# ScalarE, not VectorE, copies the transposed probabilities out of PSUM in an attention kernel

## The chip, the cores and the metric

The kernel runs on the 8 NeuronCores of one Trainium2 chip. Every core runs the same program on two of the sixteen sequences and needs nothing from the other cores. The metric is the device time in microseconds of the slowest core. Five engines matter: TensorE (PE in the profile: matmuls and transposes, always into PSUM), VectorE (DVE), ScalarE (ACT), GpSimd (POOL) and SyncE (SP, which issues every DMA). Each engine executes its own instructions strictly in the order written, and they meet only at semaphores.

## The reference

```python
x = L0_attn_x                                        # (16, 2048, 1024) float32
x = x + layernorm(attention(layernorm(x), WQ, WK, WV))
x = x + layernorm(ffn(layernorm(x), w_int8, weight_scale, bias))
# attention: q, k, v = x @ W.T; scores = q @ k.T / 32; causal mask; softmax; @ v
# ffn: rms norm; round to 8 bits by the row's largest |x|; @ (w_int8 * weight_scale).T + bias
```

The sequence has 2048 rows, so causal attention works on 16 blocks of 128 rows; the block at place t has t+1 blocks of keys and values to its left, itself included.

## The kernel before, in words

Products that need float32 accuracy are made of bfloat16 pairs: a value is its high half plus a low half, and high x high, high x low and low x high are added in PSUM. So an ordinary product is three matmuls.

A short opening builds weights. Then, for each of the two sequences, a first stage normalizes the rows and makes keys and values (`kg`, `value`; `kgh`/`kgl`, `vh`/`vl`), and a second stage runs attention and the feed-forward layer on 16 query blocks. The change touches the second stage alone. Its loop variable i counts query blocks, in the order `TAU`, which alternates a short and a long block: 7, 15, 0, 14, 1, 13, 2, 12, 3, 11, 4, 10, 5, 9, 6, 8. Turn i does the scores of block i+1, the attention of block i, the feed-forward layer of block i-1 and the last layer norm of block i-2.

Three counts set the shape of a turn. K (`n_pieces(i + 1)`) is the number of score pieces of up to 512 keys of the next block. P (`len(blocks(i))`) is the number of groups of up to four key blocks in which the probabilities of the present block are transposed. With the order of `TAU`:

- Even i: the present block is short (P is 1 or 2) and the next is long: K is 4 in turns 0, 2, 4 and 6, and 3 in turns 8, 10, 12 and 14.
- Odd i: the present block is long and the next is short. In turns 1, 3, 5 and 7 P is 4 and K is 1; in turns 9, 11 and 13 P is 3 and K is 2; in turn 15 P is 3 and K is 0.

**TensorE** in a turn (loop of `pe()`): all score pieces but the last; the transposes of the first two groups of probabilities (`p_transpose`, line 553, into one of two PSUM banks `tp`); the last score piece; where `ff_late` says so, half a feed-forward product that was left over; then `attend(p)`, the product of group p with the values (lines 568 to 570, which begin only when group p has been copied to `ptb`), with the transposes of group p+1 before `attend(p)`; ahead of the last `attend`, the transposes of the quantized rows `qn` (`q_transpose`, line 579); then the feed-forward products (`dense`, line 589).

**ScalarE** in a turn (loop of `act()`): `stat_1` (a small inverse square root for block i-1, lines 666 and 669); `exponent` of block i+1 where K is 1 or 2 (line 711, waits for `row_max`); `stat_3` (lines 668, 669, waits for `ep_bs`); `finish` of block i-2 (inverse square root on the variance from `ep_d`, then, when `ep_e` has made the offset, a pass over 128x1024 into `yy`, line 727); `exponent` where K is 3 or more; `p_hi`, the high half of the probabilities (line 720).

**VectorE** in a turn (loop of `dve()`): `ep_a` and `ep_b` (statistics and scaled residual of block i-1; line 926 needs the rows `xc` that SyncE loads); then, where K is 3 or more: `ep_bs`, `score_out` 0, `ep_c` (the quantized rows `qn`, lines 946 to 959), `score_out` 1, `ep_d` (lines 975 to 982), `score_out` 2 where K is 4, the copies of the first two groups (`pt_out`, line 902), `ep_e` (lines 987 and 989, waits for ScalarE's inverse square root), the last `score_out` (line 881) and `row_max` (line 889). Where K is less: `score_out` and `row_max` with the copies of groups 0 and 1 among them (behind `row_max` where K is 1, ahead of the last piece where K is 2), `ep_bs`, `ep_d`, the copy of group 2, `ep_e`, `ep_c`, the copy of group 3. Both end with `qt_out` (line 966) and `p_lo` (line 895).

**GpSimd** adds `yy` to `xc` (line 463) when line 727 is done; **SyncE** then stores the block and loads the `xc` rows of a later block into the same buffer. There is no planner: every order is written out by hand in these loops.

Of the kernel before, what the change touches and what calls it, by code (L numbers as in the profile page):

```python
# [32 lines left out]
def build_nc(NSEQ, S):  # L33
    NCH = S // 128
# [20 lines left out]
    T, V, SC, G, SY = nc.tensor, nc.vector, nc.scalar, nc.gpsimd, nc.sync  # L55
# [121 lines left out]
    def blocks(i):  # L177

        nb = TAU[i] + 1
        return [list(range(b, min(b + 4, nb))) for b in range(0, nb, 4)]  # L180
# [59 lines left out]
    bank, before = {}, {}  # L240
# [15 lines left out]
    def wait_full(eng, *key):  # L256
        eng.wait_ge(full[bank[key]], before[key] + 1)
# [397 lines left out]
    def act():  # L655
# [46 lines left out]
        def stat_3(s, i):  # L702
            t, b = s * NCH + i, 32 + 32 * (i % 2)
            SC.wait_ge(v_s3, t + 1)
            rsqrt(col(b + 14), col(b + 13)).then_inc(a_s3, 1)

        def exponent(s, i):
            b = 32 + 32 * (i % 2)
            r = row[i % 2][:, 0:128 * (TAU[i] + 1)]
            SC.wait_ge(v_max, s * NCH + i + 1)  # L710
            SC.activation(r, r, AF.Exp, bias=col(b + 4), accum_out=col(b + 5)).then_inc(a_exp, 1)
# [10 lines left out]
        def finish(s, i):  # L722
            t, b = s * NCH + i, 32 + 32 * (i % 2)
            SC.wait_ge(v_s4, t + 1)
            rsqrt(col(b + 22), col(b + 21), 1e-5).then_inc(a_s4, 1)
            SC.wait_ge(v_nb, t + 1)
            SC.activation(yy, yy, AF.Identity, bias=col(b + 23),  # L727
                          scale=col(b + 22)).then_inc(a_z, 1)


        def w_hi(d, k):
            SC.wait_ge(w_in[2 * (d % 2) + k], 16 * (d // 2 + 1))
# [27 lines left out]
        for s in range(NSEQ):  # L760
            for c in range(4 if s else 0):
                norm(s, 0, c)
                lt_out_hi(s, 0, c)
            for g in range(NG):
                for e in range(EC):
                    key = ("KG", s, g, e)
                    wait_full(SC, *key)
                    SC.copy(kgh[:, e * S + g * 512:e * S + g * 512 + 512],  # L768
                            PS[bank[key]]).then_inc(a_kg, 1)
                    if g + 1 < NG:  # L770
                        if e in (1, 5):
                            norm(s, g + 1, e // 4)
                        if e in (3, 7):
                            lt_out_hi(s, g + 1, e // 4)
                for h in range(2):
                    if g + 1 < NG:
                        norm(s, g + 1, 2 + h)
                    if s == 0 and g == 0 and h == 0:
                        SC.wait_ge(hs_out[0], 16)
                        SC.wait_ge(hs_out[1], 16)  # L780
                        SC.wait_ge(vs_out[0], 16 * EC)
                        SC.wait_ge(vs_out[1], 16 * EC)
                        SC.wait_ge(fs_out, 16 * EC)
                    for c in range(4):
                        key = ("V", s, g, h, c)
                        wait_full(SC, *key)
                        o = (4 * g + c) * E + h * 512
                        SC.copy(vh[:, o:o + 512], PS[bank[key]]).then_inc(a_v, 1)  # L788
                    if g + 1 < NG:
                        lt_out_hi(s, g + 1, 2 + h)  # L790
            for i in range(-1, NCH + 2):
                K = n_pieces(i + 1)
                if 0 <= i - 1 < NCH:
                    stat_1(s, i - 1)
                if 0 < K < 3:
                    exponent(s, i + 1)
                if 0 <= i - 1 < NCH:
                    stat_3(s, i - 1)
                if 0 <= i - 2 < NCH:
                    finish(s, i - 2)  # L800
                if K >= 3:
                    exponent(s, i + 1)
                if K:
                    p_hi(s, i + 1)


    def dve():
# [84 lines left out]
        def p_lo(s, i):  # L892
# [1 line left out]
            V.wait_ge(a_ph, s * NCH + i + 1)  # L894
            V.tensor_tensor(pl[:, 0:nk], row[i % 2][:, 0:nk], ph[:, 0:nk],
                            ALU.subtract).then_inc(v_pl, 1)

        def pt_out(s, i, p):
            key = ("PT", s, i, p)
            nb = len(blocks(i)[p])  # L900
            wait_full(V, *key)
            V.tensor_copy(ptb[p % 2][:, :, 0:nb],  # L902
                          TP[bank[key] - 6].rearrange("p (a m t) -> p a m t", a=2, m=4)
                          [:, :, 0:nb]).then_inc(free[bank[key]], 1)

        def ep_a(s, i):

# [109 lines left out]
        for s in range(NSEQ):  # L1017
# [27 lines left out]
            for i in range(-1, NCH + 2):  # L1045
                K = n_pieces(i + 1)
                P = len(blocks(i)) if 0 <= i < NCH else 0
                e1 = 0 <= i - 1 < NCH
                e2 = 0 <= i - 2 < NCH
                if e1:  # L1050
                    ep_a(s, i - 1)
                    ep_b(s, i - 1)
                if K >= 3:

                    if e1:
                        ep_bs(s, i - 1)
                    score_out(s, i + 1, 0)
                    if e1:
                        ep_c(s, i - 1)
                    score_out(s, i + 1, 1)  # L1060
                    if e2:
                        ep_d(s, i - 2)
                    if K > 3:
                        score_out(s, i + 1, 2)
                    for p in range(min(P, 2)):
                        pt_out(s, i, p)
                    if e2:
                        ep_e(s, i - 2)
                    score_out(s, i + 1, K - 1)
                    row_max(s, i + 1)  # L1070
                    for p in range(2, P):
                        pt_out(s, i, p)
                else:

                    if K:
                        score_out(s, i + 1, 0)
                    if K == 1:
                        row_max(s, i + 1)
                    for p in range(min(P, 2)):
                        pt_out(s, i, p)  # L1080
                    if K == 2:
                        score_out(s, i + 1, 1)
                        row_max(s, i + 1)
                    if e1:
                        ep_bs(s, i - 1)
                    if e1 and not P:
                        ep_c(s, i - 1)
                        qt_out(s, i - 1)
                    if e2:
                        ep_d(s, i - 2)  # L1090
                    if P > 2:
                        pt_out(s, i, 2)
                    if e2:
                        ep_e(s, i - 2)
                    if e1 and P:
                        ep_c(s, i - 1)
                    if P > 3:
                        pt_out(s, i, 3)
                if e1 and P:
                    qt_out(s, i - 1)  # L1100
                if K:
                    p_lo(s, i + 1)
# [42 lines left out]
```

## Time and profile before

| | us |
|---|---|
| time before, median of 3 runs | 1874.46 (1871.99 to 1876.28) |
| profiled execution, its own time | 1877.38 |
| its span on the slowest core | 1875.8 (other cores 1855.6 to 1869.7) |
| PE busy | 1674.7 (89%) |
| DVE busy | 814.6 (43%) |
| ACT busy | 348.3 (19%) |
| POOL busy | 86.4 (5%) |

"Busy" is the time in which at least one instruction of an engine ran; matmuls overlap, so a TensorE that is never idle still may not be at its peak. The two attention stages lie at about 520 to 988 us and 1394 to 1862 us. Idle time of TensorE counts as lost time there, if nothing later absorbs it; idle time of another engine costs nothing in itself. `<-` names what ended a wait. PEclk is the granted clock of TensorE as a share of 2.4 GHz: 1.00 is 2.4 GHz, 0.50 is 1.2 GHz.

### The profile page before, as it was taken

The numbers are of one execution on the slowest core, as the hardware profiler recorded it, in microseconds if no ns is written. First come the engines' busy times: TensorE is split into PE (matmuls) and PEld (weight loads), VectorE is DVE, ScalarE is ACT, GpSimd is POOL, SyncE is SP. The second block draws the span as 40 slices with busy tenths as digits, with TensorE's granted clock in tenths as the row PEclk, the third lists the DMA queues.
The fourth block names the chain that finished last, engine by engine and source line by source line (L and its number), as shares of the span: only waits on it lengthen the run. The fifth ranks groups of instructions, "written<-read, shape, count | busy, mean of one in ns | idle before, by whom it ended". The sixth has DMA issues, their size and how long they took to land.

```text
span 1875.8 us, 24419 instructions; the slowest of 8 cores (1855.6 to 1875.8 us)
## 1 busy us (share of the span) xinstructions
PE 1674.7 (89%) x8734; PEld 813.2 (43%) x8864; DVE 814.6 (43%) x1602; ACT 348.3 (19%) x617; POOL 86.4 (5%) x49
## 2 busy tenths in 40 slices
PE   7565999999999899999972999999999999999984
PEld 3232444444444444444431444444444454444442
DVE  4431323231134566656664223232113656666565
ACT  4221222221110122111112222221011111221111
POOL 0100000000000011011010000000000010111011
PEclk9787999999999999999985899999999999999998
DMA  7457435342410111111113444453240111111111
GB/s 235 160 183 230 157 124 160 120 146 90 121 71 1 68 68 46 57 68 46 46 45 135 147 145 149 134 162 117 69 145 23 34 53 50 68 68 49 54 45 46
DMA packets 60502, 184.58 MB, mean 98 GB/s; under 512 B 6752, under 2 KB 6752, under 8 KB 60128
## 3 DMA queue, kind: packets, MB, share of 16 engines
q1 hardware_dynamic: 60384, 183.00, 30.0%
q8 instruction: 74, 1.21, 0.3%
q14 instruction: 44, 0.36, 0.1%
HBM read 138.94 MB, written 44.04 MB: 98 GB/s over the span
## 4 chain that ended last, share of the span: by engine, by line
PE 74%; DVE 11%; DMA 5%; issue 5%; ACT 3%; SPq 1%; POOL 1%; DVEq 0%; ACTq 0%; POOLq 0%
PE ps L520 6%; PE ps L503 6%; PE ps L504 6%; PE ps L505 6%; PE ps L519 6%; PE ps L521 6%; PE ps L539 5%; PE ps L538 5%; PE ps L570 5%; PE ps L537 5%; PE ps L569 5%; PE ps L568 5%; PE ps L589 4%; DMA vst<-wv 2%; PE tp L486 1%
## 5 line engine op out<-in xcount | busy, mean ns | idle before, releaser
L503 PE MATMUL ps<-lt,hs 128*128 128x512 bf16 x512 | 196.4, 384 | 31.1 <-DMA hs<-h_s 20.5
L568 PE MATMUL ps<-vh,ptb 128*128 128x512 bf16 x516 | 201.2, 390 | 20.9 <-DVE ptb L902 20.6
L539 PE MATMUL ps<-kgh,qb 128*128 128x512 bf16 (+3 forms) x636 | 217.7, 347 | 0.6
L538 PE MATMUL ps<-kgl,qb 128*128 128x512 bf16 (+3 forms) x628 | 214.7, 346 | 0.6
L569 PE MATMUL ps<-vl,ptb 128*128 128x512 bf16 x528 | 205.4, 389 | 10.6 <-DVE ptb L902 9.3
L537 PE MATMUL ps<-kgh,qb 128*128 128x512 bf16 (+3 forms) x628 | 214.7, 346 | 0.2
L570 PE MATMUL ps<-vh,ptb 128*128 128x512 bf16 x540 | 210.8, 390 | 1.2 <-issue 0.4
L504 PE MATMUL ps<-lt,hs 128*128 128x512 bf16 x512 | 196.3, 383 | 0.0
L505 PE MATMUL ps<-lt,hs 128*128 128x512 bf16 x512 | 196.1, 383 | 0.0
L520 PE MATMUL ps<-wvs,lt 128*128 128x512 bf16 x510 | 193.3, 379 | 0.8
L521 PE MATMUL ps<-wvs,lt 128*128 128x512 bf16 x498 | 188.7, 379 | 0.1
L519 PE MATMUL ps<-wvs,lt 128*128 128x512 bf16 x496 | 188.0, 379 | 0.7
L1028 DVE TENSOR_TENSOR kgl<-ps,kgh 128x512 bf16<-128x512 f32 x64 | 44.3, 691 | 281.8 <-ACT kgh L768 281.8
L463 POOL TENSOR_TENSOR xc<-xc,yy 128x1024 f32<-128x1024 f32 x32 | 75.2, 2350 | 1661.5 <-ACT yy L727 1661.5
L1041 DVE TENSOR_TENSOR vl<-ps,vh 128x512 bf16<-128x512 f32 x64 | 41.8, 691 | 224.6 <-ACT vh L788 224.3
L666 ACT ACTIVATE stc<-stc,c 128x1 f32<-128x1 f32 x96 | 28.3, 295 | 527.1 <-DVE stc L915 247.5
L589 PE MATMUL ps<-wfb,qt 128*128 128x512 bf16 x498 | 118.9, 388 | 4.4 <-DVE yy L975 3.3
L881 DVE TENSOR_SCALAR_CACHE_REDUCE row<-ps 128x512 f32<-128x512 f32 (+3 forms) x80 | 48.8, 610 | 132.7 <-PE ps L539 95.6
L568 PEld LDWEIGHTS ps<-vh,ptb 128*128 128x128 bf16 x544 | 54.4, 100 | 93.0 <-issue 40.5
L768 ACT CAST kgh<-ps 128x512 bf16<-128x512 f32 x64 | 37.4, 585 | 296.1 <-PE ps L505 296.1
L503 PEld LDWEIGHTS ps<-lt,hs 128*128 128x128 bf16 x512 | 50.5, 99 | 93.3 <-issue 35.7
L539 PEld LDWEIGHTS ps<-kgh,qb 128*128 128x128 bf16 x640 | 62.6, 98 | 57.7
(95 smaller groups left out, 1976.0 us busy)
## 6 DMA issues: line engine op xcount, KB each, us to landing
hs<-h_s SPq DMA_DIRECT2D x64, 512.0 KB, 3.8
wvs<-wv_s SPq DMA_DIRECT2D x128, 256.0 KB, 2.8
xin<-x SPq DMA_DIRECT2D x32, 512.0 KB, 4.7
q_s<-lt SPq DMA_DIRECT2D x32, 512.0 KB, 3.7
qb<-q_s SPq DMA_DIRECT2D x32, 512.0 KB, 4.5
xc<-x SPq DMA_DIRECT2D x32, 512.0 KB, 3.7
out<-xc SPq DMA_DIRECT2D x32, 512.0 KB, 2.7
wst<-wq SPq DMA_DIRECT2D x8, 512.0 KB, 5.8
```

What stands on the lines that cost most here:

```text
L503: T.matmul(ps, w[:, 0, f], x[:, :, 0, f], start=(f == 0), stop=False)
L504: T.matmul(ps, w[:, 0, f], x[:, :, 1, f], start=False, stop=False)
L505: t = T.matmul(ps, w[:, 1, f], x[:, :, 0, f], start=False, stop=(f == EC - 1))
L519: T.matmul(ps, x[:, c, 0, j], wt[:, 0], start=(j == 0), stop=False)
L520: T.matmul(ps, x[:, c, 0, j], wt[:, 1], start=False, stop=False)
L521: t = T.matmul(ps, x[:, c, 1, j], wt[:, 0], start=False, stop=(j == EC - 1))
L537: T.matmul(ps[:, 0:w], q[:, 0, j], kgh[:, r], start=(j == 0), stop=False)
L538: T.matmul(ps[:, 0:w], q[:, 0, j], kgl[:, r], start=False, stop=False)
L539: t = T.matmul(ps[:, 0:w], q[:, 1, j], kgh[:, r], start=False, stop=(j == EC - 1 and k + 1 < len(ws)))
L568: T.matmul(ps, pb[:, 0, m], vh[:, o], start=(b == 0), stop=False)
L569: T.matmul(ps, pb[:, 0, m], vl[:, o], start=False, stop=False)
L570: t = T.matmul(ps, pb[:, 1, m], vh[:, o], start=False, stop=(b == nb - 1))
```

## The change

`pt_out` moves from VectorE's program to ScalarE's, with ScalarE's copy in place of VectorE's. VectorE's loop loses its calls and is otherwise as before. ScalarE's loop is written anew: where K is 3 or more, `stat_3`, the copies of groups 0 and 1, `finish`, `exponent`; where K is 2, the copies of groups 0 and 1 come ahead of `exponent`, where K is 1 or 0 behind it; then `stat_3`, the copy of group 2, `finish`, the copy of group 3; `p_hi` ends the turn as before. TensorE's, GpSimd's and SyncE's programs are not touched.

```diff
--- before.py
+++ after.py
@@ -727,6 +727,14 @@
             SC.activation(yy, yy, AF.Identity, bias=col(b + 23),
                           scale=col(b + 22)).then_inc(a_z, 1)
 
+        def pt_out(s, i, p):
+            key = ("PT", s, i, p)
+            nb = len(blocks(i)[p])
+            wait_full(SC, *key)
+            SC.copy(ptb[p % 2][:, :, 0:nb],
+                    TP[bank[key] - 6].rearrange("p (a m t) -> p a m t", a=2, m=4)
+                    [:, :, 0:nb]).then_inc(free[bank[key]], 1)
+
 
         def w_hi(d, k):
             SC.wait_ge(w_in[2 * (d % 2) + k], 16 * (d // 2 + 1))
@@ -792,14 +800,35 @@
                 K = n_pieces(i + 1)
                 if 0 <= i - 1 < NCH:
                     stat_1(s, i - 1)
-                if 0 < K < 3:
+                P = len(blocks(i)) if 0 <= i < NCH else 0
+                if K >= 3:
+
+                    if 0 <= i - 1 < NCH:
+                        stat_3(s, i - 1)
+                    for p in range(min(P, 2)):
+                        pt_out(s, i, p)
+                    if 0 <= i - 2 < NCH:
+                        finish(s, i - 2)
                     exponent(s, i + 1)
-                if 0 <= i - 1 < NCH:
-                    stat_3(s, i - 1)
-                if 0 <= i - 2 < NCH:
-                    finish(s, i - 2)
-                if K >= 3:
-                    exponent(s, i + 1)
+                    for p in range(2, P):
+                        pt_out(s, i, p)
+                else:
+                    if K == 2:
+                        for p in range(min(P, 2)):
+                            pt_out(s, i, p)
+                    if K:
+                        exponent(s, i + 1)
+                    if K < 2:
+                        for p in range(min(P, 2)):
+                            pt_out(s, i, p)
+                    if 0 <= i - 1 < NCH:
+                        stat_3(s, i - 1)
+                    if P > 2:
+                        pt_out(s, i, 2)
+                    if 0 <= i - 2 < NCH:
+                        finish(s, i - 2)
+                    if P > 3:
+                        pt_out(s, i, 3)
                 if K:
                     p_hi(s, i + 1)
 
@@ -894,14 +923,6 @@
             V.wait_ge(a_ph, s * NCH + i + 1)
             V.tensor_tensor(pl[:, 0:nk], row[i % 2][:, 0:nk], ph[:, 0:nk],
                             ALU.subtract).then_inc(v_pl, 1)
-
-        def pt_out(s, i, p):
-            key = ("PT", s, i, p)
-            nb = len(blocks(i)[p])
-            wait_full(V, *key)
-            V.tensor_copy(ptb[p % 2][:, :, 0:nb],
-                          TP[bank[key] - 6].rearrange("p (a m t) -> p a m t", a=2, m=4)
-                          [:, :, 0:nb]).then_inc(free[bank[key]], 1)
 
         def ep_a(s, i):
 
@@ -1062,22 +1083,16 @@
                         ep_d(s, i - 2)
                     if K > 3:
                         score_out(s, i + 1, 2)
-                    for p in range(min(P, 2)):
-                        pt_out(s, i, p)
                     if e2:
                         ep_e(s, i - 2)
                     score_out(s, i + 1, K - 1)
                     row_max(s, i + 1)
-                    for p in range(2, P):
-                        pt_out(s, i, p)
                 else:
 
                     if K:
                         score_out(s, i + 1, 0)
                     if K == 1:
                         row_max(s, i + 1)
-                    for p in range(min(P, 2)):
-                        pt_out(s, i, p)
                     if K == 2:
                         score_out(s, i + 1, 1)
                         row_max(s, i + 1)
@@ -1088,14 +1103,10 @@
                         qt_out(s, i - 1)
                     if e2:
                         ep_d(s, i - 2)
-                    if P > 2:
-                        pt_out(s, i, 2)
                     if e2:
                         ep_e(s, i - 2)
                     if e1 and P:
                         ep_c(s, i - 1)
-                    if P > 3:
-                        pt_out(s, i, 3)
                 if e1 and P:
                     qt_out(s, i - 1)
                 if K:
```

## Rows read from the trace of the kernel before

**Rows 1.** First attention stage: us; busy PE, PEld, DVE, ACT, POOL; PEclk, DMA share, GB/s.

```profile
520.00:988.00 468.00, 431.52 (x2367) 215.68 (x2410) 274.31 (x607) 77.39 (x157) 32.94 (x14) 0.97 0.14 48
```

**Rows 2.** Waits of TensorE, whole span: total us, times, longest.

```profile
PE tp L579 <- DVE qn L959: 31.0, 10, 7.6
...
PE ps L568 <- DVE ptb L902: 20.6, 11, 3.6
...
PE ps L569 <- DVE ptb L902: 9.3, 4, 3.0
```

**Rows 3.** Timeline of TensorE, first attention: start, us, instruction, [idle before it <-releaser].

```profile
561.12 0.38 PE L568 MATMUL ps<-vh,ptb 128*128 128x512 bf16 x1 [3.17 <-DVE ptb L902]
...
679.70 0.38 PE L568 MATMUL ps<-vh,ptb 128*128 128x512 bf16 x1 [2.04 <-DVE ptb L902]
...
736.70 0.38 PE L568 MATMUL ps<-vh,ptb 128*128 128x512 bf16 x1 [1.27 <-DVE ptb L902]
...
803.37 0.61 PE L579 MATMUL tp<-ident_b,qn 128*128 128x128 bf16 x8 [1.81 <-DVE qn L959]
...
827.92 0.38 PE L568 MATMUL ps<-vh,ptb 128*128 128x512 bf16 x1 [0.43 <-DVE ptb L902]
...
860.23 0.61 PE L579 MATMUL tp<-ident_b,qn 128*128 128x128 bf16 x8 [2.33 <-DVE qn L959]
...
883.61 0.38 PE L569 MATMUL ps<-vl,ptb 128*128 128x512 bf16 x1 [1.73 <-DVE ptb L902]
...
918.09 0.61 PE L579 MATMUL tp<-ident_b,qn 128*128 128x128 bf16 x8 [2.25 <-DVE qn L959]
...
940.27 0.59 PE L569 MATMUL ps<-vl,ptb 128*128 128x512 bf16 x1 [2.99 <-DVE ptb L902]
...
968.43 0.61 PE L579 MATMUL tp<-ident_b,qn 128*128 128x128 bf16 x8 [1.47 <-DVE qn L959]
```

**Rows 4.** Busy time by stretch, columns as in rows 1, ahead of and behind waits.

```profile
680.00:684.00 4.00, 4.00 (x13) 1.46 (x12) 3.77 (x9) 0.41 (x2) 0.00 (x0) 0.61 0.00 0
...
860.00:864.00 4.00, 3.77 (x24) 2.03 (x25) 2.33 (x4) 0.00 (x0) 0.00 (x0) 1.00 0.59 167
...
937.00:940.00 3.00, 0.28 (x5) 0.10 (x2) 2.90 (x7) 0.50 (x2) 0.00 (x0) 1.00 0.00 0
...
940.00:944.00 4.00, 3.73 (x10) 1.54 (x12) 0.71 (x6) 3.37 (x4) 2.13 (x1) 0.57 0.00 0
```

**Rows 5.** Groups by line, ScalarE copies from PSUM: busy us, mean ns.

```profile
L788 ACT CAST vh<-ps 128x512 bf16<-128x512 f32 x64 | 37.5, 585 | 235.4 <-PE ps L521 232.5
...
L694 ACT COPY lt<-tp 128x1024 bf16<-128x1024 bf16 x32 | 32.4, 1014 | 8.2 <-PE tp L486 8.2
```

**Rows 6.** Timelines of VectorE and ScalarE in turn 1.

```profile
560.07 1.29 DVE L902 COPY ptb<-tp 128x1024 bf16<-128x1024 bf16 x2
...
560.22 0.40 ACT L711 ACTIVATE row<-row,stc 128x128 f32<-128x128 f32 x1 [2.41 <-DVE stc L889]
560.53 0.19 ACT L711 ACTIVATION_READ_ACCUMULATOR row<-row,stc 128x1 f32 x1
```

**Rows 7.** Timelines of VectorE and ScalarE in turn 9.

```profile
796.02 0.21 DVE L982 BATCH_NORM_AGGREGATE stc<-stc 128x2 f32<-128x12 f32 x1
796.48 0.69 DVE L902 COPY ptb<-tp 128x1024 bf16<-128x1024 bf16 x1 [0.25 <-PE tp L553]
797.09 0.15 DVE L987 SCALAR_TENSOR_TENSOR stc<-stc 128x1 f32<-128x1 f32 x1
...
796.32 0.30 ACT L666 ACTIVATE stc<-stc,c 128x1 f32<-128x1 f32 x1 [2.43 <-DVE stc L982]
796.71 0.20 ACT L669 ACTIVATE stc<-stc 128x1 f32<-128x1 f32 x1
```

**Rows 8.** Timeline of VectorE, a copy of turn 6 and line 926 of turn 7.

```profile
720.53 0.55 DVE L902 COPY ptb<-tp 128x768 bf16<-128x768 bf16 x1
...
733.08 1.41 DVE L926 SCALAR_TENSOR_TENSOR xc<-ps,stc,xc 128x512 f32<-128x512 f32 x2 [1.82 <-DMA xc<-x]
```

## The prediction

> **What bounds the kernel now.** I read the page's busy times first, then the waits of TensorE, then its timeline turn by turn, then VectorE and ScalarE around each wait. TensorE is the bound: in the first attention stage it is busy 431.5 of 468 us at a granted clock of 0.97, VectorE 274.3 (59%), ScalarE 77.4 (17%) [rows 1]. So an engine's work counts only where TensorE waits for it. In both attention stages it waits 20.6 + 9.3 = 29.9 us for `ptb`, the copies that move, and 31.0 us for `qn`, of which two waits of 7.6 at the end of a stage have nothing to do with the copies [rows 2].
>
> The timeline sorts these waits by the shape of the turn [rows 3]. K is 1 (turns 1, 3, 5, 7): four waits for `ptb`, with 3.17 in turn 1, 2.04 in turn 5 and 1.27 in turn 7. K is 3 (turns 10, 12, 14): 0.43, 1.73 and 2.99 for `ptb`. P is 3 (turns 9, 11, 13, 15): 1.81, 2.33, 2.25 and 1.47 for `qn`. Turn 15 has a small one for `ptb` besides. The second sequence repeats this; the totals leave out only its turn 7 [rows 2, 3].
>
> A wait can cost more than itself. A stretch of 4 us shows it: after the 2.99 us wait the granted clock is 0.57 and after the 2.04 us wait 0.61, so most of the stretch ran at 1.2 GHz; after the 2.33 us wait it is 1.00, 2.4 GHz throughout [rows 4]. At 0.57 the loss is 0.43 x 4 = 1.7 us of TensorE's work. I price such a stretch at 1.7. Waits near 3 us were followed by one, waits near 2 only at times.
>
> **What the change removes.** Where K is 3, VectorE reaches the copies only behind `ep_c` and `ep_d`, while TensorE has long transposed. ScalarE will reach them behind `stat_3`, which is early in these turns, and copy beside the last score piece. The three waits go: 0.43 + 1.73 + 2.99 = 5.15, twice 10.3 us, and with turn 14's wait its half clock, 2 x 1.7 = 3.4. Gain 13.7. The small wait of turn 15 goes too, but TensorE then only waits longer for `qn`. What is late next in turns 10 to 14 is the score piece itself, so I see no second wait there that takes this back. Where K is 4 nothing waits for the copy, and nothing is won.
>
> **The copy's price.** ScalarE takes 1014 ns for the same 128x1024 bf16 out of PSUM, line 694 [rows 5]; VectorE takes 0.69 [rows 7]. So a full copy is 0.33 slower; a 512 wide one I take near line 788's 0.585 [rows 5]. There are 80, at most 81 us more on ScalarE, which has room on average. VectorE loses at most 80 x 0.69 = 55 us, counted at nothing: its lateness matters only in the places priced here.
>
> The Trainium skill, "Perfetto Trace Analysis", Optimizing Scalar/DVE Operations, says that where either engine can do an operation, VectorE is the faster if it has a performance mode, and that handing work to ScalarE may make sense if VectorE is saturated. At 59% over the stage it is not [rows 1], which would make the change a loss of 0.33 per exposed copy; but in the 3 us before the 2.99 us wait it is busy 2.90 [rows 4], and there the rule would count a gain.
>
> **K is 1: a longer wait.** Here the copy of group 0 is what TensorE waits for. Now VectorE starts it as soon as the row maximum is out, at 560.07, and its first half of the 1.29 us pair ends near 560.73; TensorE starts at 561.12 [rows 3, 6]. In the change it is queued behind `exponent`, which starts at 560.22, takes 0.40 and reads its accumulator until 560.72 [rows 6]. The copy starts about 560.65 and ends at 561.66, 0.9 later. `exponent` grows by some 0.1 per block of keys, so I take 0.9, 1.0, 1.1 and 1.0 for turns 1, 3, 5 and 7: 4.0, for both sequences 8.0 us. From below: the slower copy alone, 8 x 0.33 = 2.6. From above: exponent, accumulator and slower copy with nothing overlapped, 8 x 1.2 = 9.6. I take 8.0, which is the nearest to the rows of turn 1. All of it is on the path, since TensorE has nothing else in its queue.
>
> **P is 3: a later `qn`.** The copy of group 2 stands on ScalarE ahead of `finish`. In turn 9 the variance is out at 796.02 + 0.21; ScalarE's inverse square root runs from 796.32 to 796.91, beside VectorE's copy from 796.48, and `ep_e` starts at 797.09 [rows 7]. In the change the copy still starts at 796.48, as TensorE's transposes end only then, but lasts until 797.49; the inverse square root, queued behind it, takes its 0.6 to about 798.05, and `ep_e` starts at 798.15. So `ep_e`, `ep_c` and `qn` are 1.05 later, and TensorE waits 2.9 for `qn` instead of 1.81. In turns 11, 13 and 15 the group has 3, 2 and 1 blocks and the copy is shorter by 0.2 for each that is missing; I take 0.7, 0.4 and 0.3. Sum 2.45, twice 4.9 us. From below it is 0 (the transposes done before the variance, so that the copy hides); from above 8 x 1.05 = 8.4. Where P is 4 the same delay of some 2 us hides behind `attend(2)`, which comes before the `qn` transposes.
>
> **A later residual load.** In turns 4 and 6, K is 4, `finish` now stands behind a copy that waits for the last transposes. In turn 6 VectorE's copy starts at 720.53 after a score piece [rows 8]; ScalarE could start near 720.4, needs some 0.8 for 768 columns, and then the inverse square root of 0.6: `ep_e`, the last score piece and the row maximum come about 0.85 later. So do `yy`, GpSimd's addition, SyncE's store and its load of the next `xc` rows, for which line 926 of turn 7 already waits 1.82 [rows 8]. That moves turn 7's wait by 0.85, twice 1.7, and turn 5's by perhaps 0.4, twice 0.8: 2.5 us. From below 0, if the load is not what is late; from above twice that. No transfer is added or removed.
>
> **New half-clock stretches.** After the change the waits of turns 9, 11 and 13 are 2.9, 3.0 and 2.65, that of turn 7 about 3.1 in the first sequence, those of turn 15 some 2.3. From the waits of rows 3 and 4 I count five new stretches over both sequences, 8.5 us; from below 0, from above ten, 17 us.
>
> **The sum.** 8.0 + 4.9 + 2.5 + 8.5 - 13.7 = +10.2 us. The profiled execution's own time is 1877.4 (its span 1875.8), so it would be 1887.6. It lies 2.9 above the median of the runs, 1874.5; against that I predict 1884.7.
>
> **The rivals.**
>
> Balance. The waits move as above, but no new half clock comes: 8.0 + 4.9 + 2.5 - 13.7 = +1.7, 1876.2. For it: 2.33 us passed at full clock. Against it: 2.04 did not [rows 3, 4].
>
> Faster. The place is turns 10, 12 and 14, where VectorE is late, and the price 13.7. It decides if the sixteen turns that I charge (K = 1 and P = 3) become later by less than 13.7 / 16 = 0.86 us each, half clocks included. With 2.6 for the slower copies alone and group 2 hidden it is 1874.5 - 13.7 + 2.6 = 1863.4. For it: VectorE works without a pause there [rows 4], and ScalarE is idle 83% of the stage [rows 1]. Against it: the order of ScalarE's program puts `exponent` and the copy of group 2 ahead of what TensorE waits for, whatever its share of busy time.
>
> Worse. Ten new half-clock stretches instead of five, and the residual load at its upper bound: +10.2 + 8.5 + 2.5 = 21.2, 1895.7. For it: waits near 3 us were followed by low clock. Against it: the lengthened waits of turns 13 and 15 stay under that.
>
> **How the numbers follow.** Forecast 50% (its own range 1879 to 1892), balance 22%, faster 17%, worse 11%. What a measurement of this kernel can tell from no change is about 0.2%, 3.7 us, so the limits are 1870.7 and 1878.2. Faster takes most of its case and a little of the balance: 0.18. Same takes most of the balance, the lower edge of the forecast and the upper edge of the faster case: 0.22. Slower is the rest: 0.60. A range from 1869 to 1896 leaves out most of the faster case and part of the worse one.
>
> **What would show it.** Right: the `ptb` waits of turns 10, 12 and 14 are gone, with turn 14's low clock; those of turns 1, 5 and 7 are 4.1, 3.5 and about 3.1, released by ScalarE's copy, which starts behind line 711's accumulator; in turn 9 the inverse square root starts after the copy of group 2, and the `qn` wait is near 2.9; more stretches show a granted clock under 1.00. Wrong: `qn` waits no longer than now, a copy that starts before `exponent` in the turns with K = 1, new waits in turns 10 to 14, or waits as predicted at a clock that stays at 2.4 GHz. A total below 1870 would say that a later result of VectorE, freed of its copies, was worth more than the places where I looked.

## The result, and the profile after

The changed kernel takes 1884.93, 1890.26 and 1891.29 us, the kernel before, run beside it, 1876.28 (median; 1871.99 to 1878.01). Here and below only executions count in which no die's cores ran at a lower granted clock than the other's; three of the changed kernel, 1950.55 us and longer, did. The ratio is 1.0071, its 95% interval 1.0044 to 1.0097: 13.3 us slower, by 8 to 18.

The profiled execution of after took 1884.93 us. It is only 7.5 above that of before, because before's slowest core, core 4, was an outlier among its own cores (1875.8, the others up to 1869.7). So I compare means over the eight cores: the time of both attention stages (from the first score matmul to the last `qn` transpose) is 934.9 before and 946.6 after, +11.7. The other stages agree within about 1 us.

The busy times of after, from the page, then the group of the copies (line, engine, operation, tiles, count | busy us, mean ns | idle before, what ended it):

```profile
PE 1687.6 (90%) x8864; PEld 815.2 (43%) x8864; DVE 772.5 (41%) x1522; ACT 412.2 (22%) x697; POOL 86.2 (5%) x49
```

```profile
L734 ACT COPY ptb<-tp 128x1024 bf16<-128x1024 bf16 (+3 forms) x80 | 68.2, 883 | 287.3 <-PE tp L553 287.0
```

VectorE is 42 us less busy than before (814.6), ScalarE 64 more (348.3), under the 81 that the prediction allowed. TensorE, whose program is unchanged, is busy some 7 us longer: 1686.5 for 1679.5, each the mean of the six cores whose record holds all 8864 matmuls (the page of before, with 1674.7, lacks 130 of them).

The waits of TensorE in after (total us, times, longest), against [rows 2]:

```profile
PE tp L579 <- DVE qn L980: 35.5, 10, 7.6
...
PE ps L568 <- ACT ptb L734: 25.6, 8, 4.2
...
PE ps L568 <- DVE xc L947: 2.0, 2, 1.1
```

The copy is now waited for 8 times in place of 15, all 8 where K is 1, and for 25.6 us in place of 29.9. `qn` costs 4.5 us more. A wait that was not there before is the one on line 947 (line 926 of before, `ep_b`: it reads the attention result out of PSUM and adds it to the loaded rows `xc`, and so sets when the attention banks come free).

The same by turn, in the timeline of TensorE in the first attention stage (turns 1, 3, 5, 7, then 9, 11, 13, and two of turn 15), against [rows 3]:

```profile
561.95 0.58 PE L568 MATMUL ps<-vh,ptb 128*128 128x512 bf16 x1 [4.01 <-ACT ptb L734]
...
623.16 0.59 PE L568 MATMUL ps<-vh,ptb 128*128 128x512 bf16 x1 [4.22 <-ACT ptb L734]
...
681.67 0.59 PE L568 MATMUL ps<-vh,ptb 128*128 128x512 bf16 x1 [2.91 <-ACT ptb L734]
...
738.99 0.38 PE L568 MATMUL ps<-vh,ptb 128*128 128x512 bf16 x1 [1.96 <-ACT ptb L734]
...
806.65 0.61 PE L579 MATMUL tp<-ident_b,qn 128*128 128x128 bf16 x8 [2.81 <-DVE qn L980]
...
865.21 0.98 PE L579 MATMUL tp<-ident_b,qn 128*128 128x128 bf16 x8 [2.93 <-DVE qn L980]
...
923.28 1.01 PE L579 MATMUL tp<-ident_b,qn 128*128 128x128 bf16 x8 [2.47 <-DVE qn L980]
...
958.98 0.38 PE L568 MATMUL ps<-vh,ptb 128*128 128x512 bf16 x1 [0.99 <-DVE xc L947]
...
971.78 0.61 PE L579 MATMUL tp<-ident_b,qn 128*128 128x128 bf16 x8 [2.17 <-DVE qn L980]
```

The waits of turns 10, 12 and 14 are gone. Apart from the `qn` wait at each stage's end (7.6 as before), all others are longer. The second column tells more than the wait: the first `attend` matmul after the waits of turns 1, 3 and 5 takes 0.58 to 0.59 us, where one at full clock takes 0.38, as in turn 7. The clock behind four of these waits, turns 7, 9, 11 and 13 (columns as in [rows 1], the clock third from the end):

```profile
739.00:743.00 4.00, 4.00 (x19) 1.85 (x20) 2.52 (x5) 0.86 (x3) 0.00 (x0) 1.00 0.00 0
807.00:811.00 4.00, 4.00 (x16) 1.57 (x14) 1.50 (x3) 0.00 (x0) 0.00 (x0) 0.57 0.48 139
865.00:869.00 4.00, 3.79 (x16) 1.96 (x17) 1.63 (x3) 0.00 (x0) 0.00 (x0) 0.57 0.58 175
923.00:927.00 4.00, 3.72 (x16) 1.95 (x17) 1.80 (x4) 0.00 (x0) 0.00 (x0) 0.57 0.53 165
```

After the wait of turn 7 the clock is 1.00. After those of turns 9, 11 and 13 most of the stretch ran at 1.2 GHz; turn 11's was at 1.00 before, after 2.33 us [rows 4].

Counting this on every core, turn by turn, gives the whole balance. A stretch is one of the short spells at 1.2 GHz of the clock's record; it is put to the wait that it follows. Each turn occurs 16 times (8 cores, 2 sequences).

| turn, what is waited for | mean wait before, us | after | stretches before, of 16 | after |
|---|---|---|---|---|
| 1, copy | 3.15 | 4.00 | 12 | 15 |
| 3, copy | 3.40 | 4.20 | 12 | 16 |
| 5, copy | 2.12 | 3.02 | 12 | 16 |
| 7, copy | 0.59 | 2.03 | 0 | 4 |
| 9, `qn` | 1.99 | 2.81 | 5 | 10 |
| 11, `qn` | 2.17 | 2.77 | 8 | 16 |
| 13, `qn` | 2.25 | 2.40 | 1 | 15 |
| 15, `qn` | 1.47 | 2.17 | 0 | 4 |
| 10, 12, 14, copy | 0.37, 1.56, 2.78 | none | 0, 0, 7 | none |
| 15, ahead of `attend` | 0.58 | 1.18 | 0 | 0 |

Per core and both sequences: where K is 1 the waits grow by 8.0 us (2 x 3.99), for `qn` by 4.5, turn 15 ahead of `attend` by 1.2, and turns 10, 12 and 14 give back 9.4. Together +4.3 us (65.9 to 70.2). Stretches rise from 7.1 to 12.0 per core, and what they lose (half their length) from 12.4 to 22.4 us: +10.0. The two make 14.3, and the attention time grew by 11.7. Most of the difference is counted twice: a stretch can begin before the wait is over, and there is nothing to lose while TensorE is idle. Half of TensorE's busy time in the stretches is 12.2 us before and 20.5 after, +8.3; with the waits that makes 12.6, and 0.9 stays without a place.

### The profile page after: what moved, and what is told of

The parts are those of the page before. It is cut to its first block, busy times and chain, and to the rows that moved or that the text cites. A ratio compares the mean times of both kernels' runs of the same rounds, so it can differ in the third digit from the quotient of the medians.

```text
span 1883.3 us, 24549 instructions; the slowest of 8 cores (1869.2 to 1883.3 us)
## 1 busy us (share of the span) xinstructions
PE 1687.6 (90%) x8864; PEld 815.2 (43%) x8864; DVE 772.5 (41%) x1522; ACT 412.2 (22%) x697; POOL 86.2 (5%) x49
## 4 chain that ended last, share of the span: by engine, by line
PE 74%; DVE 9%; DMA 6%; issue 4%; ACT 4%; POOL 1%; SPq 1%; DVEq 0%; ACTq 0%; POOLq 0%
PE ps L503 6%; PE ps L521 6%; PE ps L519 6%; PE ps L520 6%; PE ps L504 6%; PE ps L505 6%; PE ps L539 6%; PE ps L538 6%; PE ps L537 6%; PE ps L568 5%; PE ps L570 5%; PE ps L569 5%; PE ps L589 4%; DMA vst<-wv 2%; PE tp L486 1%
## 5 line engine op out<-in xcount | busy, mean ns | idle before, releaser
L568 PE MATMUL ps<-vh,ptb 128*128 128x512 bf16 x544 | 214.4, 394 | 27.7 <-ACT ptb L734 25.6
L537 PE MATMUL ps<-kgh,qb 128*128 128x512 bf16 (+3 forms) x640 | 219.2, 347 | 0.0
L538 PE MATMUL ps<-kgl,qb 128*128 128x512 bf16 (+3 forms) x640 | 219.2, 347 | 0.0
L539 PE MATMUL ps<-kgh,qb 128*128 128x512 bf16 (+3 forms) x640 | 219.2, 347 | 0.0
L569 PE MATMUL ps<-vl,ptb 128*128 128x512 bf16 x544 | 213.5, 393 | 0.0
L570 PE MATMUL ps<-vh,ptb 128*128 128x512 bf16 x544 | 213.4, 392 | 0.0
L519 PE MATMUL ps<-wvs,lt 128*128 128x512 bf16 x512 | 194.0, 379 | 0.0
L520 PE MATMUL ps<-wvs,lt 128*128 128x512 bf16 x512 | 194.0, 379 | 0.0
L521 PE MATMUL ps<-wvs,lt 128*128 128x512 bf16 x512 | 194.0, 379 | 0.0
L734 ACT COPY ptb<-tp 128x1024 bf16<-128x1024 bf16 (+3 forms) x80 | 68.2, 883 | 287.3 <-PE tp L553 287.0
```

What stands on the lines that cost most here:

```text
L519: T.matmul(ps, x[:, c, 0, j], wt[:, 0], start=(j == 0), stop=False)
L520: T.matmul(ps, x[:, c, 0, j], wt[:, 1], start=False, stop=False)
L521: t = T.matmul(ps, x[:, c, 1, j], wt[:, 0], start=False, stop=(j == EC - 1))
L537: T.matmul(ps[:, 0:w], q[:, 0, j], kgh[:, r], start=(j == 0), stop=False)
L538: T.matmul(ps[:, 0:w], q[:, 0, j], kgl[:, r], start=False, stop=False)
L539: t = T.matmul(ps[:, 0:w], q[:, 1, j], kgh[:, r], start=False, stop=(j == EC - 1 and k + 1 < len(ws)))
```

## The experiments

My theory after this reading: the handover pays wherever ScalarE can start the copy when TensorE has transposed, and loses where another step of ScalarE stands ahead of it; the loss is then doubled by the clock. The rivals: the slower copy itself is the loss, or ScalarE is too loaded, whatever the order. All kernels were timed against the kernel before on the same chip, in five rounds. "Attention", "waits" and "half clock" are means over the cores as above.

| kernel | ratio to before [95%] | attention, us | waits | half clock | stretches |
|---|---|---|---|---|---|
| before | | 934.9 | 65.9 | 12.4 | 7.1 |
| after | 1.0071 [1.0044, 1.0097] | 946.6 | 70.2 | 22.4 | 12.0 |
| copies first where K is 1 | 0.9909 [0.9891, 0.9927] | 915.4 | 51.4 | 8.5 | 5.0 |
| square root first where P is 3 | 1.0022 [1.0010, 1.0034] | 938.5 | 65.2 | 19.0 | 9.5 |
| both of these | 0.9852 [0.9836, 0.9867] | 907.5 | 46.7 | 4.9 | 2.9 |
| ScalarE copies only where K is 3 or 4 | 0.9963 [0.9950, 0.9975] | 926.2 | 58.7 | 11.9 | 6.1 |
| ScalarE copies only where K is under 3 | 1.0094 [1.0081, 1.0107] | 951.3 | 76.6 | 20.1 | 10.5 |
| after, waits filled | 0.9951 [0.9936, 0.9966] | 927.1 | 42.0 | 0.9 | 0.5 |
| both of these, `qn` waits filled | 0.9819 [0.9804, 0.9833] | 902.5 | 38.8 | 0.0 | 0.0 |
| before, VectorE reordered | 0.9937 [0.9919, 0.9954] | 923.4 | 56.1 | 11.9 | 6.6 |

**1. Copies ahead of `exponent` where K is 1.** In ScalarE's loop:

```diff
-                    if K == 2:
-                        for p in range(min(P, 2)):
-                            pt_out(s, i, p)
+                    for p in range(min(P, 2)):
+                        pt_out(s, i, p)
                     if K:
                         exponent(s, i + 1)
-                    if K < 2:
-                        for p in range(min(P, 2)):
-                            pt_out(s, i, p)
```

> The changed kernel, but where K is 1 ScalarE makes the copies of groups 0 and 1 ahead of exponent, as it already does where K is 2. Theory (queue order): in turns 1, 3, 5 and 7 TensorE waits longer because the copy stands behind exponent. With the copy first, the next thing that TensorE waits for is VectorE's line that frees the attention banks (end at 559.7 in turn 1 before): waits of about 2.1, 2.3, 0.8 and 0 us instead of 4.0, 4.2, 2.9 and 2.0; some 16 us and two to four half-clock stretches less than the changed kernel over both sequences, about 8 us faster than before (ratio near 0.996). Rival (slow copy): ScalarE's copy is 0.33 us slower and late by whatever it stands behind, row maximum included; then the waits fall only by exponent's 0.6 us, to 3.4, 3.6, 2.3 and 1.4, some 5 us in all, and the kernel stays about 8 us slower than before (ratio 1.004).

Measured: 0.9909. ScalarE's timeline in turn 1, first in after, then here, and last a line of TensorE's waits here:

```profile
560.20 0.40 ACT L711 ACTIVATE row<-row,stc 128x128 f32<-128x128 f32 x1 [2.41 <-DVE stc L918]
560.51 0.19 ACT L711 ACTIVATION_READ_ACCUMULATOR row<-row,stc 128x1 f32 x1
560.60 1.90 ACT L734 COPY ptb<-tp 128x1024 bf16<-128x1024 bf16 x2
```

```profile
552.56 1.91 ACT L734 COPY ptb<-tp 128x1024 bf16<-128x1024 bf16 x2
...
555.07 0.40 ACT L711 ACTIVATE row<-row,stc 128x128 f32<-128x128 f32 x1 [0.60 <-DVE stc L914]
```

```profile
PE ps L568 <- DVE xc L943: 10.3, 8, 1.8
```

In after the copy starts when line 711's accumulator is read; before that, ScalarE stood idle for 2.41 us until VectorE's row maximum let `exponent` begin. Placed first, the copy is over before the row maximum is there, and `exponent` waits only 0.60. TensorE no longer waits for the copy at all, but for the attention banks that VectorE's `ep_b` frees. Turns 1, 3 and 5 wait 1.84, 1.81 and 0.29, and of 51 stretches in turns 1 to 7 none is left. So the order was the loss here, not the slower copy; the gain is larger than expected because the clock went with the waits.

**2. The inverse square root ahead of the copy of group 2 where P is 3.** `finish` is cut in two: `finish_a` (the square root) and `finish_b` (the pass over `yy`).

```diff
-                    if P > 2:
+                    if P > 3:
+                        pt_out(s, i, 2)
+                    if 0 <= i - 2 < NCH:
+                        finish_a(s, i - 2)
+                    if P == 3:
                         pt_out(s, i, 2)
                     if 0 <= i - 2 < NCH:
-                        finish(s, i - 2)
+                        finish_b(s, i - 2)
```

> The changed kernel, but where P is 3 ScalarE takes the inverse square root of finish ahead of the copy of group 2, and the pass over yy behind that copy. Theory (queue order): the inverse square root is late only because it stands behind the copy; the waits for qn in turns 9, 11, 13 and 15 return to the values before, 1.8, 2.3, 2.25 and about 1.5 to 2, from 2.8, 2.9, 2.5 and 2.2; that is 4 to 5 us, and with it four to six half-clock stretches of 1.7 us go: 10 to 14 us faster than the changed kernel, near the time before (ratio 0.999 to 1.002). The waits where K is 1 stay. Rival (load): ScalarE's added work as such delays the later steps; then the qn waits stay within 0.3 us of the changed kernel and the ratio stays near 1.007.

Measured: 1.0022, just above the expected range and well below the rival's 1.007. The timeline of turn 9 in after: VectorE's variance, then ScalarE, then VectorE's `ep_e`:

```profile
798.31 0.21 DVE L1003 BATCH_NORM_AGGREGATE stc<-stc 128x2 f32<-128x12 f32 x1
...
798.76 1.01 ACT L734 COPY ptb<-tp 128x1024 bf16<-128x1024 bf16 x1 [2.58 <-PE tp L553]
799.67 0.30 ACT L666 ACTIVATE stc<-stc,c 128x1 f32<-128x1 f32 x1
800.05 0.20 ACT L669 ACTIVATE stc<-stc 128x1 f32<-128x1 f32 x1
...
800.37 0.16 DVE L1008 SCALAR_TENSOR_TENSOR stc<-stc 128x1 f32<-128x1 f32 x1 [1.85 <-ACT stc L669]
```

And here ScalarE's timeline in turn 9, then TensorE's in turns 9 and 11:

```profile
796.05 0.29 ACT L666 ACTIVATE stc<-stc,c 128x1 f32<-128x1 f32 x1 [2.44 <-DVE stc L1011]
796.44 0.20 ACT L669 ACTIVATE stc<-stc 128x1 f32<-128x1 f32 x1
796.55 0.99 ACT L737 COPY ptb<-tp 128x1024 bf16<-128x1024 bf16 x1
```

```profile
803.21 0.61 PE L579 MATMUL tp<-ident_b,qn 128*128 128x128 bf16 x8 [1.92 <-DVE qn L988]
...
859.83 0.61 PE L579 MATMUL tp<-ident_b,qn 128*128 128x128 bf16 x8 [2.68 <-DVE qn L988]
```

In after the variance is out at 798.52, and `ep_e` starts 1.85 later, as a 1.01 us copy lies between. Here the square root runs at once. Mean `qn` waits fall to 1.92, 2.35, 2.32 and 1.05. The miss is in the clock: turn 9 lost all its stretches (10 to 0), turn 11 half (16 to 8), but turn 13 keeps 15 of 16 at a wait of 2.32, where before had 1 at 2.25.

**3. Both.** The two diffs above together.

> Both changes of order at once. Theory (queue order): the two gains lie in different turns and add up; 26 to 30 us faster than the changed kernel, so 13 to 18 us faster than before (ratio 0.990 to 0.993). Rival (slow copy, load): no faster than the better of the two alone, at best level with before.

Measured: 0.9852, better than the expected range, and the sum of the two gains: their ratios add up to 0.9860, inside the interval, and in attention time -31.2 and -8.1 us stand beside -39.1. Two lines of TensorE's waits:

```profile
PE tp L579 <- DVE qn L984: 31.0, 10, 7.9
...
PE ps L568 <- DVE xc L951: 11.2, 8, 2.3
```

`qn` is back at before's 31.0, the copy is waited for nowhere, and the 11.2 us that are left ahead of `attend` are VectorE's `ep_b`. The waits are 19.2 us below before and the half clock 7.5. The whole handover, slower copies included, is worth 1.5% once ScalarE's order lets it.

**4. ScalarE copies only where K is 3 or 4.** VectorE's `pt_out` and its calls stay where K is less, and ScalarE's order there is that of before:

```diff
                 else:
-                    if K == 2:
-                        for p in range(min(P, 2)):
-                            pt_out(s, i, p)
                     if K:
                         exponent(s, i + 1)
...
-                    if P > 2:
-                        pt_out(s, i, 2)
```

> ScalarE copies only in the turns with K of 3 or more, in the changed kernel's order; in the others VectorE copies as before the change. Theory (queue order): all of the gain and none of the loss. TensorE's waits for the copy in turns 10, 12 and 14 are gone (0.4, 1.7 and 3.0 before), those where K is 1 stay at 3.2, 3.6, 2.0 and 1.3, those for qn at 1.8, 2.3, 2.25 and 1.5: about 10 us of waits and two half-clock stretches less, 11 to 14 us faster than before (ratio 0.993 to 0.994). Rival (slow copy): ScalarE's slower copy delays the last score piece's turn as well, and less than half of the 10 us shows.

Measured: 0.9963. The direction is right, the size a little over half of what I expected (0.37% for 0.6 to 0.7). The waits of turns 10, 12 and 14 (9.4 us) are gone, yet the waits fall by 7.2 only and the half clock by 0.5. The timelines of turn 15 show one part of it, TensorE's first, then VectorE's ahead of it:

```profile
949.59 0.38 PE L568 MATMUL ps<-vh,ptb 128*128 128x512 bf16 x1 [1.82 <-DVE ptb L921]
```

```profile
947.22 1.41 DVE L945 SCALAR_TENSOR_TENSOR xc<-ps,stc,xc 128x512 f32<-128x512 f32 x2 [1.42 <-DMA xc<-x]
```

TensorE's wait there rose from a mean of 0.58 to 1.86, because VectorE, which has to copy after `ep_b`, waits for the rows `xc`. So 2 x 1.28 = 2.6 us of the 9.4 are given back there. The other part is the clock: turn 14 has no stretch any more (7 before) and turn 5 one (12 before, at 1.93 us for 2.12), but turn 13 has 13 (1 before), at the same wait of 2.25.

**5. ScalarE copies only where K is under 3.** The reverse of 4: where K is 3 or 4 VectorE's calls stay as they were.

> The reverse of the kernel in which only the turns with K of 3 or more copy on ScalarE: here ScalarE copies only in the turns with K below 3, in the changed kernel's order, and VectorE copies in the others, as before the change. Theory (queue order): all of the loss and none of the gain. Waits where K is 1 as in the changed kernel (4.0, 4.2, 2.9, about 2), qn waits where P is 3 as there (2.8, 2.9, 2.4, 2.2), and the waits of turns 10, 12 and 14 back at 0.4, 1.7 and 3.0: 8 to 10 us slower than the changed kernel, ratio to before 1.011 to 1.013. Rival (interplay): the two halves don't add up, because a later TensorE lets VectorE catch up in turns 10 to 14; then it is level with the changed kernel, ratio 1.007.

Measured: 1.0094, under the expected range and above the interplay's 1.007. The ratio alone doesn't set it apart from the changed kernel, whose interval reaches 1.0097; the attention time does, 951.3 for 946.6. The lines of TensorE's waits:

```profile
PE tp L579 <- DVE qn L983: 35.8, 10, 8.0
...
PE ps L568 <- ACT ptb L734: 25.5, 8, 4.2
...
PE ps L568 <- DVE ptb L926: 9.3, 6, 2.9
```

The loss is in this half of the change, and what the other half gave back is the 9.3 us of the last line: the waits of turns 10, 12 and 14 are there again. But the attention time is only 4.7 us longer than in after, where I expected 8 to 10: turn 7 waits 1.50 us for 2.03, turn 15's wait ahead of `attend` (1.18) is gone, and the half clock is 2.3 us less. So the two halves do act on each other, but not by the rival's way, as the waits of turns 10, 12 and 14 are there in full. 4 and 5 add up to +0.57% where the whole is +0.71%, which agrees within the intervals.

**6. After, with its waits filled.** TensorE does matmuls whose results nobody reads, into a free bank, where it would wait: 12 ahead of `attend(0)` in turns 1, 3 and 5, 5 in turn 7, and 8 ahead of the `qn` transposes in turns 9, 11 and 13.

```diff
+        def filler(s, i, n):
+            key = ("SC", s, i + 2, 0)
+            wait_empty(T, *key)
+            for m in range(n):
+                T.matmul(PS[bank[key]], kgh[:, 0:128], kgh[:, 0:512], start=True, stop=True)
...
+                if K == 1:
+                    filler(s, i, 5 if i == 7 else 12)
...
+                if K == 2 and i > 7:
+                    filler(s, i, 8)
```

> The changed kernel with extra matmuls on TensorE whose results nobody reads, put into its longest waits and shorter than these: 12 of 128x512 ahead of attend(0) in turns 1, 3 and 5 (2.6 us each time), 5 in turn 7, 8 ahead of the qn transposes of turns 9, 11 and 13 (1.7 us). Nothing else is changed, and no result depends on them. Theory (half clock): they change nothing in what TensorE waits for, so attend and the qn transposes start when they did, but the stretches at 1.2 GHz behind these waits are gone: of 12 such stretches per core in the two attention stages (22 us of lost work as a mean over the cores) at most 4 are left, and the kernel is 12 to 18 us faster than the changed one, near the time before (ratio 0.998 to 1.001). Rival (only the waits count): the granted clock does not carry the loss; then the time stays within 3 us of the changed kernel (ratio 1.006 to 1.008), or is worse where a filler outlasts its wait.

Measured: 0.9951, past what either theory expected. TensorE's timeline in turn 1, then the stretch behind that wait and the one behind turn 11's (columns as in [rows 1]):

```profile
556.81 2.75 PE L587 MATMUL ps<-kgh 128*128 128x512 bf16 x11
...
560.99 0.38 PE L568 MATMUL ps<-vh,ptb 128*128 128x512 bf16 x1 [1.43 <-ACT ptb L744]
```

```profile
561.00:565.00 4.00, 4.00 (x19) 1.85 (x20) 3.29 (x8) 0.85 (x3) 0.00 (x0) 1.00 0.00 0
...
858.00:862.00 4.00, 3.50 (x23) 1.89 (x24) 2.57 (x5) 0.00 (x0) 0.00 (x0) 1.00 0.60 168
```

Eleven of the matmuls are in the row and take 2.75 us, and 1.43 of the wait are left. `attend` still starts when ScalarE's copy lets it. But its first matmul takes 0.38 and the clock behind it is 1.00 in both stretches. The half clock falls from 22.4 to 0.9 us and the attention time by 19.5. Useless work in the waits takes some 22 us off the changed kernel (1.0071 to 0.9951). No wait got shorter for any reason but the filling, so what was won is the clock's part; and it is more than the change had added (10.0), as the 12.4 us of before are of the same kind.

**7. Both orders, and the `qn` waits of turns 9, 11 and 13 filled.** Experiment 3 with `filler(s, i, 6)` in the second place alone.

> The kernel with both changes of order (copies ahead of exponent where K is 1, inverse square root ahead of the copy of group 2 where P is 3) and 6 extra matmuls that nobody reads (1.3 us) ahead of the qn transposes of turns 9, 11 and 13, whose waits there are 1.9, 2.7 and 2.25. Theory (half clock): that kernel has three short stretches at 1.2 GHz per core left in the attention stages, 4.9 us of lost work; those behind qn waits go, so 2 to 4 us faster than it, ratio to before 0.983 to 0.984. Rival (only the waits count): no change, ratio 0.985, or up to 1 us slower.

Measured: 0.9819, 1837.49 to 1844.6 us, the fastest of all: 34 us under the kernel before beside it. That is better than the expected 0.983 to 0.984, whose lower end the interval just reaches, and the interval leaves the rival's 0.985 out. None of the 23 stretches that experiment 3 has left in turns 1 to 15 is there any more; they had cost 4.9 us per core, and the attention time fell by 5.0.

**8. Before, with VectorE's order alone.** No copy moves to ScalarE; VectorE does the same copies earlier (the calls that these replace are taken out, which is not shown):

```diff
                     score_out(s, i + 1, 1)
+                    if K == 3:
+                        for p in range(min(P, 2)):
+                            pt_out(s, i, p)
                     if e2:
                         ep_d(s, i - 2)
...
+                    if K == 1:
+                        pt_out(s, i, 0)
                     if K:
                         score_out(s, i + 1, 0)
```

> The kernel before, every copy still on VectorE, with a new order only: where K is 3 the copies of groups 0 and 1 stand ahead of ep_d instead of behind it, where K is 1 the copy of group 0 stands ahead of score_out and row_max. Theory (queue order): what the copy stands behind decides, and not which engine makes it. In turns 10, 12 and 14 TensorE's waits of 0.4, 1.7 and 3.0 us go; in turns 1, 3, 5 and 7 the copy ends some 0.4 to 1.2 us earlier (waits of about 2.7, 3.0, 1.3 and 0.1 instead of 3.2, 3.6, 2.0 and 1.3); with fewer half-clock stretches 14 to 20 us faster than before (ratio 0.989 to 0.993). Rival (relief): the gain needs VectorE's time to be freed; VectorE has the same work here, so whatever is put behind the copies becomes late in its turn and the ratio stays within 0.997 to 1.001.

Measured: 0.9937, just above the expected range (up to 0.993, inside the interval), and clear of the rival's (0.997 to 1.001). The waits of turns 10, 12 and 14 are gone without any handover, and those of turns 1, 3, 5 and 7 fall to 2.64, 2.75, 1.33 and none. What stays worse than in experiment 3, in TensorE's waits and then in its timeline of turn 15:

```profile
PE tp L579 <- DVE qn L959: 30.9, 10, 7.6
...
PE ps L568 <- DVE ptb L902: 18.9, 8, 2.9
```

```profile
948.29 0.53 PE L568 MATMUL ps<-vh,ptb 128*128 128x512 bf16 x1 [2.72 <-DVE ptb L902]
```

VectorE copies only when `ep_b` is done, ScalarE need not wait for that: 18.9 us ahead of `attend` here, 11.2 in experiment 3. Turn 15 waits 2.72 in the row (0.58 before), 2.98 in the mean, and is followed by half clock in all 16. So this order alone gives about 40% of what order and the free engine give together (0.63% of 1.48%); another order of VectorE may give more, which no run tried.

## Why the prediction came out as it did

The forecast of +10.2 us stands beside +13.3 measured, and the sign has the reason that was given. Step by step, against the means of the table by turn:

**The copies where K is 3.** Right: the waits are gone, 9.4 us for 10.3, and no new one came in turns 10 to 14.

**Their half clock.** Mis-sized. I took two stretches at turn 14 from one core [rows 4]; over all cores it had 7 of 16, 0.9 per core. And what went there came back in turn 13, 1 to 15 of 16. Experiments 4 and 5 show it alone: with turn 14's wait gone, turn 13 has 13 stretches at 2.25 us; with it kept, none at 2.39. Turns 13 and 14 together have 8 before, 13 in 4 and 15 in 5. Turn 13 comes first, so turn 14's wait can't be what kept its clock up. What goes with it in every kernel here is turn 12's wait of 1.56 us: where that is kept (before, experiment 5) turn 13 has 1 and 0 stretches, where it is gone (after and experiments 1 to 4 and 8) 11 to 16. The last section shows what that wait moves.

**K is 1.** The mechanism is as predicted, the copy behind line 711's accumulator, and turns 1, 3 and 5 lengthened by 0.85, 0.80 and 0.90 where I had 0.9, 1.0 and 1.1 for the copy. On the profiled core they are 4.01 and 2.91 in turns 1 and 5, where I had named 4.1 and 3.5.

**P is 3.** The mechanism is right, as turn 9 shows: 0.82, 0.60, 0.15 and 0.70, together 4.5 for 4.9. That the sum is so near is partly luck, as turns 13 and 15 differ from my 0.4 and 0.3 in opposite ways.

**The later residual load.** Mis-sized, and part of it in another place. Turn 7 grew by 1.44; 1.0 of that was the copy's, so the load takes at most some 0.4 rather than 0.85, and turn 5 shows nothing of it. On the profiled core turn 7 waits 1.96, far from the 3.1 that I had named. VectorE's wait for the rows in turn 7 is shorter than before (1.82 [rows 8]), while in turn 15, which I had not named, it is now late:

```profile
734.55 1.41 DVE L947 SCALAR_TENSOR_TENSOR xc<-ps,stc,xc 128x512 f32<-128x512 f32 x2 [1.08 <-DMA xc<-x]
...
957.43 1.41 DVE L947 SCALAR_TENSOR_TENSOR xc<-ps,stc,xc 128x512 f32<-128x512 f32 x2 [1.39 <-DMA xc<-x]
```

There it costs TensorE 1.2 us in both sequences. I had said that turn 15's wait goes; it has another releaser and is longer.

**New half clock.** Five new stretches were forecast, 5.75 per core came (46 on 8 cores), at 1.87 us each (22.4 / 12.0) for my 1.7. They spread over all eight turns that were lengthened, and the most came where the wait hardly grew (turn 13, 1 to 15 of 16). So the near count is luck: I put stretches where waits are long, and length alone does not decide. With turn 14's at 0.9 per core in place of 2, the net term was forecast at +5.1 (8.5 - 3.4) and is +10.0 (+8.3 over busy time alone). This is the term that missed, and more than the waits' own balance (+4.3, forecast +5.1) it decides the result.

**The rivals.** "Balance" needed a clock that stays: the waits alone would indeed have given +4.3, but the clock did not stay. "Faster" was to win if the sixteen charged turns got later by less than 0.86 us each, half clocks included. Their waits got later by 12.5 / 16 = 0.78 (8.0 + 4.5), and their stretches added 10.8 / 16 = 0.67 (46 / 8 at 1.87): 1.45 together. "Worse" had the load at twice its term and ten new stretches; neither came.

**Whether VectorE was saturated.** The copy takes 1.01 us on ScalarE and 0.69 on VectorE [rows 7]. Where VectorE had no pause, the handover won (experiment 4); where it had pauses, it lost with ScalarE's order of the change (experiment 5) and won with the copies first (experiments 1 and 3, whose 0.9909 and 0.9852 go beyond the 0.9963 of experiment 4 alone). The Trainium skill, "Perfetto Trace Analysis", Optimizing Scalar/DVE Operations, sees sense in handing work over when VectorE is saturated; experiments 4 and 5 agree with that, 1 and 3 don't, and there the measurement decides: the place in the receiving queue counted for more.

**Open.** The 0.9 us between the two terms and the attention time; and what sets the load's time in turn 15, which the trace shows only as a wait on the DMA.

## What to carry to other kernels

When work goes to an idle engine, look at what stands ahead of it in that engine's own order, and at what that waits for: 17% busy did not help a copy that was queued behind a step waiting 2.41 us. Count waits of TensorE over all cores and all turns, and price each with the clock behind it; on one core I read two stretches where the mean had 0.9. Where a wait can't be removed, unread matmuls in it can win back the clock's part of it (some 22 us here).

## What was not expected of the hardware

The length of a wait alone does not say whether the clock falls behind it. Turn 9 of after waits 2.81 us on every core and both sequences, and the clock falls in 10 of 16; turn 13 falls in 1 of 16 before and in 13 of 16 in experiment 4, both at 2.25 us; in experiment 5 it falls in none at 2.39. The stretches of 4 us behind turn 13's wait in experiment 4, and behind those of turns 13 and 14 in experiment 5:

```profile
913.10:917.10 4.00, 4.00 (x18) 1.79 (x18) 2.46 (x4) 0.00 (x0) 0.00 (x0) 0.60 0.46 137
```

```profile
926.80:930.80 4.00, 4.00 (x25) 2.02 (x25) 3.06 (x5) 0.00 (x0) 0.00 (x0) 1.00 0.43 135
948.80:952.80 4.00, 4.00 (x12) 1.41 (x12) 0.62 (x5) 3.47 (x4) 2.23 (x1) 0.58 0.00 0
```

In the same 4.00 us of busy TensorE after turn 13's wait, 18 matmuls ran at 0.60 and 25 at 1.00.

What sorts these waits is where they lie. In the trace's record of the granted clock, all changes on one core fall on one even beat. Cut each wait of turn 13 at the beats: in before and the seven other kernels without filling, 41 of these waits kept the clock, and every one of them is cut by a beat; 87 lost it, and 54 of those are not cut. Within each kernel the waits that lost the clock are, without exception, those with the longest uncut piece. Turn 9 of after is sorted the same way: the six waits that kept the clock are cut nearest to the middle. And turn 12's wait sets where turn 13's lies. From the end of turn 11's wait to the start of turn 13's it takes 57.29 us before, with a stretch at turn 11, and 55.60 without one; in experiment 4 it takes 55.62 and 53.93. So without turn 12's wait that of turn 13 comes 1.67 us earlier on the beat. This is read from the waits on record; no run moved a wait against the beat and nothing else.

The Trainium skill, "TensorE: Matmul & The Clock Gate", Part 1, says that the chip looks at the engine's activity on a beat of its own, which doesn't start with the kernel, so that the point of a change varies between runs. Turn 9's 10 of 16 and the sorting above agree with it.
